# A three-layer GraphSAGE block: 32 of 40 edge tiles transposed by VectorE in 32x32 blocks

**Trace summary.** One profiled execution on the slowest core, in us unless ns is written; L12 is line 12 of the kernel. 1 busy time (PEld: TensorE's weight loads), 2 busy tenths in 40 slices (PEclk: granted clock), 3 DMA queues, 4 the chain that ended last, 5 costly groups with the idle time before them and its releaser, 6 DMA issues.

```text
span 1510.2 us, 21142 instructions
## 1 busy us (share of the span) xinstructions
PE 1499.4 (99%) x7265; PEld 1224.3 (81%) x7265; DVE 969.7 (64%) x2084; ACT 684.0 (45%) x1267; POOL 603.7 (40%) x532
## 2 busy tenths in 40 slices
PE   9999999999999999999999999999999999999999
PEld 7788888888888888888888888888888877888887
DVE  7999766556555686776565555568767746555552
ACT  5546552322323676776232232357677732232221
POOL 4764355666523000100444432334464463444221
PEclk9999999999999999999999999999999999999999
DMA  9999875555544888786654555489999984554535
GB/s 325 333 358 299 278 258 175 115 91 90 92 84 58 265 272 303 265 287 237 195 112 84 93 89 91 54 255 345 385 354 371 378 257 86 91 89 86 95 58 146
DMA packets 157734, 298.14 MB, mean 197 GB/s; under 512 B 21565, under 2 KB 21756, under 8 KB 157500
## 3 DMA queue, kind: packets, MB, share of 16 engines
q1 hardware_dynamic: 93180, 169.02, 32.6%
q0 software_dynamic: 29744, 64.57, 24.8%
q10 hardware_dynamic: 34704, 63.19, 11.4%
HBM read 136.54 MB, written 160.08 MB: 196 GB/s over the span
## 4 chain that ended last, share of the span: by engine, by line
PE 97%; DMA 1%; issue 1%; SPq 0%; DVE 0%; POOL 0%; ACT 0%
PE bank L758 14%; PE bank L760 14%; PE bank L759 14%; PE bank L746 10%; PE bank L850 7%; PE bank L848 7%; PE bank L849 7%; PE bank L828 7%; PE bank L827 7%; PE bank L829 7%; DMA rows_in<-x 0%; DMA residual<-x 0%; DMA rows_in<-node_x,sorted_src 0%; PE bank L791 0%; PE bank L810 0%
## 5 line engine op out<-in xcount | busy, mean ns | idle before, releaser
L758 PE MATMUL bank<-w_high,h_low 128*128 128x512 f32 x876 | 365.2, 417 | 0.0
L759 PE MATMUL bank<-w_low,h_high 128*128 128x512 f32 x876 | 346.1, 395 | 0.0
L760 PE MATMUL bank<-w_high,h_high 128*128 128x512 f32 x876 | 345.3, 394 | 0.0
L992 ACT ACTIVATE h_high<-h_pre 128x500 fp32r<-128x500 f32 x120 | 74.7, 622 | 450.0 <-DVE h_pre L1294 448.0
L610 POOL DMA_INDIRECT rows_in<-node_x,sorted_src x120 | 123.2, 1027 | 249.8 <-PE bank L746 173.8
L760 PEld LDWEIGHTS bank<-w_high,h_high 128*128 128x128 f32 x876 | 165.5, 189 | 39.9
L827 PE MATMUL bank<-xt_low,w_high 128*128 128x500 f32 x480 | 195.8, 408 | 1.8 <-issue 1.8
L848 PE MATMUL bank<-w_high,h_low 128*125 128x512 f32 x480 | 190.7, 397 | 0.0
L850 PE MATMUL bank<-w_high,h_high 128*125 128x512 f32 x480 | 190.0, 396 | 0.0
L759 PEld LDWEIGHTS bank<-w_low,h_high 128*128 128x128 f32 x876 | 165.4, 189 | 29.6
L849 PE MATMUL bank<-w_low,h_high 128*125 128x512 f32 x480 | 189.3, 394 | 0.0
(11 more groups left out here) (116 smaller groups left out, 2265.4 us busy)
## 6 DMA issues: line engine op xcount, KB each, us to landing
node_x<-xn ACTq DMA_DIRECT2D x237, 256.0 KB
rows_in<-node_z SPq DMA_DIRECT2D x158, 256.0 KB
node_z<-rows_out SPq DMA_DIRECT2D x142, 256.0 KB
out<-rows_out SPq DMA_DIRECT2D x79, 256.0 KB, 3.8
rows_in<-x SPq DMA_DIRECT2D x78, 256.0 KB
residual<-x SPq DMA_DIRECT2D x78, 256.0 KB, 5.3
rows_in<-node_x SPq DMA_DIRECT2D x24, 256.0 KB, 2.6
node_z<-bias_z SPq DMA_DIRECT2D x16, 256.0 KB
```

What stands on the lines that cost most here:

```text
L758: nc.tensor.matmul(psum, low[:, k, :], w_high("r", l)[:, k, :], start=(k == 0), stop=False)
L759: nc.tensor.matmul(psum, high[:, k, :], w_low("r", l)[:, k, :], start=False, stop=False)
L760: last = nc.tensor.matmul(psum, high[:, k, :], w_high("r", l)[:, k, :], start=False, stop=(k == K - 1))
```

**Old kernel.**

- median of 3 runs: 1505.55 us (1504.74 to 1506.71)
- span of the profiled execution: 1510.2 us
- TensorE matmul: 1499.4 us busy, 99%
- TensorE weight load: 1224.3 us, 81%
- VectorE: 969.7 us, 64%
- ScalarE: 684.0 us, 45%
- GpSimd: 603.7 us, 40%
- granted TensorE clock: 9 tenths or more in every slice
- an edge stage, 880 to 920 us: DMA share and rate: 0.52, 91 GB/s
- issue of one 256 KB transfer by SyncE, at 1002.41 us: 0.43 us

**Computes.**

```python
def _sage_conv(x, src, dst, Wp, bp, Wl, bl, Wr):
    h = jax.nn.relu(x @ Wp.T + bp)
    agg = jax.ops.segment_sum(h[src], dst, num_segments=N)
    cnt = jax.ops.segment_sum(jnp.ones((src.shape[0],), x.dtype), dst, num_segments=N)
    agg = agg / jnp.maximum(cnt, 1.0)[:, None]
    return agg @ Wl.T + bl + x @ Wr.T
...
h = jnp.maximum(_layernorm(x, axis=-1), 0.0)
x = x + _L0_gnn_ref(h, edge_index, ...)
```

**Change tried.** The first eight edge tiles of a layer are turned on TensorE as before. For the other 32, SyncE issues 16 transfers for each group of four tiles, from `rows_in` to `quads`: partition quadrant q and column quarter a go to partition quadrant a. Each transfer moves 32 partitions by 4 tiles by 128 floats (64 KB, runs of 512 bytes). VectorE then transposes each tile of `quads` in 32x32 blocks into one of two buffers (`edge_turned`, which takes two slots of `xn`), and the high and low parts are read from there instead of from PSUM. A feature's chunk of the contraction is now its number modulo 4 (step 4) instead of its number divided by 128, so Wp is loaded with four adjacent rows in each partition, and gain and shift have a second copy in that order. `quads` takes the memory of `held`, two groups deep. The ring's slots come free when the quads of their group have landed. The diff, cut to its core:

```diff
+PE_TURNS = 8
+BLOCK = 32
+QUADS = 4
...
+        quads = held.rearrange("p (b i) (q c) -> p b i q c", i=GROUP, q=QUADS)
+        edge_turned = xn[:, 0:2, :].rearrange("p s (k c) -> p s k c", k=K)
...
+        def quads_loaded(l, g):
+            first = PE_TURNS // GROUP
+            return QUADS * QUADS * DMA * (l * (GROUPS - first) // 2 + (g - first) // 2 + 1)
+
+        def blocks_turned_until(l, t):
+            return l * (EDGE_TILES - PE_TURNS) + t - PE_TURNS
...
-        def edge_turns_beside(s):
-
-            first = s + 2 * GROUP
-            if s < GROUP:
-                return [[first, first + 1], [first + 1], [first + 1], []][s]
-            return [first] if first < EDGE_TILES else []
+        def edge_xt_beside(s):
+            return [s + PE_TURNS] if s + PE_TURNS < EDGE_TILES else []
...
             def load_b(m, l):
-                sp.dma_start(stage[:], weights[l]["W" + m].rearrange("(k p) n -> p k n", p=P)
-                             ).then_inc(b_loaded, DMA)
+                w = weights[l]["W" + m]
+                w = w.rearrange("(p k) n -> p k n", k=K) if m == "p" else w.rearrange("(k p) n -> p k n", p=P)
+                sp.dma_start(stage[:], w).then_inc(b_loaded, DMA)
...
+            def load_quads(l, g):
+
+                slots = (g * GROUP) % IN_RING
+                for i in range(GROUP):
+                    sp.wait_ge(e_gathered[slots + i], edge_dma(l, g * GROUP + i, IN_RING))
+                if (g - 2) * GROUP >= PE_TURNS:
+                    sp.wait_ge(e_block_turned, blocks_turned_until(l, (g - 1) * GROUP))
+                elif l == 0:
+                    sp.wait_ge(placed, EDGE_TILES)
+                else:
+                    sp.wait_ge(late_added, LATE * l)
+                    sp.wait_ge(e_block_turned, blocks_turned_until(l, PE_TURNS))
+                for a in range(QUADS):
+                    for q in range(QUADS):
+                        sp.dma_start(quads[a * BLOCK:(a + 1) * BLOCK, g % 2, :, q, :],
+                                     rows_in[q * BLOCK:(q + 1) * BLOCK, slots:slots + GROUP, a * P:(a + 1) * P]
+                                     ).then_inc(e_quads_loaded[g % 2], DMA)
...
+                for g in (2, 3):
+                    load_quads(l, g)
...
+                for g in range(4, GROUPS):
+                    load_quads(l, g)
                 all_xn_stored(sp, l)
                 for j in range(LATE):
                     t = product_count[l] + j
-                    sp.wait_ge(turned, edge_no_of(l, EDGE_TILES - IN_RING + j) + 1)
+                    last = (EDGE_TILES - IN_RING + j) // GROUP
+                    sp.wait_ge(e_quads_loaded[last % 2], quads_loaded(l, last))
                     sp.dma_start(rows_in[:, j, :], node_x[t * P:(t + 1) * P, :]).then_inc(late_loaded[j], DMA)
...
-                if t >= IN_RING:
-                    pool.wait_ge(turned, edge_no_of(l, t - IN_RING) + 1)
+                before = t - IN_RING
+                if 0 <= before < PE_TURNS:
+                    pool.wait_ge(turned, edge_turn_no(l, before) + 1)
+                elif before >= PE_TURNS:
+                    pool.wait_ge(e_quads_loaded[before // GROUP % 2], quads_loaded(l, before // GROUP))
...
+            def by_feature_step(rows):
+                return rows.rearrange("p (c k) -> p k c", k=K)
...
-                turn(rows_in[:, t % IN_RING, :], edge_no_of(l, t))
+                turn(by_feature_step(rows_in[:, t % IN_RING, :]), edge_turn_no(l, t))
...
-                    for t in edge_turns_beside(s):
-                        edge_turn(l, t)
...
+                g = t // GROUP
+                if t < PE_TURNS:
+                    c = edge_turn_no(l, t)
+                    act.wait_ge(turned, c + 1)
+                    turned_x = bank[c % 2][:].rearrange("p (k m) -> p k m", k=K)
+                else:
+                    act.wait_ge(e_block_turned, blocks_turned_until(l, t + 1))
+                    turned_x = edge_turned[:, t % 2]
...
+            def block_turn(l, t):
+
+                g, i = t // GROUP, t % GROUP
+                if t == PE_TURNS:
+                    all_xn_stored(dve, l)
+                    dve.wait_ge(turned, node_turn_no(l, product_count[l]))
+                if i == 0:
+                    dve.wait_ge(e_quads_loaded[g % 2], quads_loaded(l, g))
+                V.transpose(edge_turned[:, t % 2].rearrange("p k (q j) -> p q k j", q=QUADS),
+                            quads[:, g % 2, i].rearrange("p q (i k) -> p q k i", k=K)).then_inc(e_block_turned, 1)
...
+                block_turn(l, PE_TURNS)
                 for s in range(EDGE_TILES):
                     g, i = s // GROUP, s % GROUP
-                    for t in edge_turns_beside(s):
+                    for t in edge_xt_beside(s):
+                        if t + 1 < EDGE_TILES:
+                            block_turn(l, t + 1)
                         edge_xt_low(l, t)
```

More of the change, by code:

```diff
@@ L124, in sage_kernel @@
         shift = sb("shift", [P, K], F32)
+        gain_p = sb("gain_p", [P, K], F32)
+        shift_p_of = sb("shift_p_of", [P, K], F32)
         shift_sum = sb("shift_sum", [P, D], F32)
@@ L271, in sage_kernel @@
         e_gathered = sems("e_gathered", IN_RING)
+        e_quads_loaded = sems("e_quads_loaded", 2)
+        e_block_turned = sem("e_block_turned")
         e_projected = sem("e_projected")
@@ L345, in late_no_of, with pe_turns_until, node_turn_no, edge_turn_no @@
             return turned_until(l) + product_count[l] + EDGE_TILES + j
+        def pe_turns_until(l):
+            return sum(product_count[i] + PE_TURNS + late_count[i] for i in range(l))
+        def node_turn_no(l, n):
+            return pe_turns_until(l) + n
+        def edge_turn_no(l, t):
+            assert t < PE_TURNS
+            return pe_turns_until(l) + product_count[l] + t
+        def late_turn_no(l, j):
+            return pe_turns_until(l) + product_count[l] + PE_TURNS + j
+        xt_no_of_turn = []
+        for l in range(LAYERS):
+            xt_no_of_turn += [node_no(l, n) for n in range(product_count[l])]
+            xt_no_of_turn += [edge_no_of(l, t) for t in range(PE_TURNS)]
+            xt_no_of_turn += [late_no_of(l, j) for j in range(late_count[l])]
+        def quads_loaded(l, g):
[3 more added lines that the diff above has]
+            return l * (EDGE_TILES - PE_TURNS) + t - PE_TURNS
         def node_dma(l, u, ring):
@@ L467, in _ @@
                     all_added(sp, EDGE_TILES * l)
-                    sp.wait_ge(turned, late_no_of(l - 1, LATE - 1) + 1)
+                    sp.wait_ge(turned, late_turn_no(l - 1, LATE - 1) + 1)
                     for u in range(IN_RING):
@@ L536, in _ @@
                     load_r(l + 1)
-                    for buf, name in ((gain, "g"), (shift, "be")):
+                    for buf, name in ((gain, "g"), (shift, "be"), (gain_p, "gp"), (shift_p_of, "bep")):
                         sp.dma_start(buf[:], weights[l + 1][name]).then_inc(affine_loaded, DMA)
@@ L556, in _ @@
                 t = product_count[LAYERS - 1] + j
-                sp.wait_ge(turned, late_no_of(LAYERS - 1, j) + 1)
+                sp.wait_ge(turned, late_turn_no(LAYERS - 1, j) + 1)
                 sp.dma_start(rows_in[:, j, :], out[t * P:(t + 1) * P, :]).then_inc(end_loaded[j], DMA)
@@ L743, in turn, with by_feature_block @@
                 if c >= 2:
-                    pe.wait_ge(xt_low_done, c - 1)
+                    pe.wait_ge(xt_low_done, xt_no_of_turn[c - 2] + 1)
                 for k in range(K):
-                    last = nc.tensor.transpose(bank[c % 2][:, k * P:(k + 1) * P], rows[:, k * P:(k + 1) * P], ident[:])
+                    last = nc.tensor.transpose(bank[c % 2][:, k * P:(k + 1) * P], rows[:, k, :], ident[:])
                 last.then_inc(turned, 1)
+            def by_feature_block(rows):
+                return rows.rearrange("p (k c) -> p k c", k=K)
+            def by_feature_step(rows):
+                return rows.rearrange("p (c k) -> p k c", k=K)
             def node_turn(l, t):
@@ L751, in node_turn @@
                 pe.wait_ge(n_xn, l * NODE_TILES + u + 1)
-                turn(xn[:, u % XN_RING, :], node_no(l, t))
+                turn(by_feature_block(xn[:, u % XN_RING, :]), node_turn_no(l, t))
             def r_product(l, high, low, psum, done):
@@ L774, in late_turn @@
                 pe.wait_ge(late_loaded[j], DMA * (l + 1))
-                turn(rows_in[:, j, :], late_no_of(l, j))
+                turn(by_feature_block(rows_in[:, j, :]), late_turn_no(l, j))
             def late_product(l, j):
@@ L907, in high_r @@
                 if l:
-                    act.wait_ge(affine_loaded, 2 * DMA * l)
+                    act.wait_ge(affine_loaded, 4 * DMA * l)
                     act.wait_ge(e_projected, EDGE_TILES * l)
@@ L917, in high_p @@
                 S.activation(w_high("p", l)[:, k, :], stage[:, k, :], ACT.Identity,
```

(45 more changed lines are left out.)

**Estimate beforehand.** The prediction took TensorE to bound the kernel everywhere. From 1505.5 us it took 40 us for the removed turns and added 5 us for first exchanges and busier DMA queues: 1470 us, range 1462 to 1492 us.

**Outcome.** Run time went down by 2.8%.

The kernel after takes 1464.29 us (1463.27 to 1464.45, four runs) against 1505.51 us (1504.74 to 1506.71, four runs): a ratio of 0.9724, 95% interval 0.971 to 0.9738, or 41.2 us less.

A forecast was written before the change was run, and what follows sets the result against it.

The forecast's parts named there:

- The gain from the turns: TensorE's chain: 96 tile turns of 0.42 us each come off the end, 40 us removed.
- the cost of the exchange: Each layer's first exchange follows closely on its gathers; 5 us allowed for that and busier DMA queues.
- two prices, of the block turn and of the exchange's issues: Edge stage: 0.7 us a block turn on VectorE; 16 issues of about 0.43 us, 7 us a group.
- VectorE's step would fit into TensorE's 5.5 us: Edge stage: VectorE's 3.3 us, 0.7 us wait and 0.7 us block turn make 4.7 us, within 5.5 us.
- The feared case: Block turn with strided operands costs 2.4 us; VectorE's step 6.4 against 5.9 us, about 1552 us; chance of slower 0.13.
- The step that failed: Whole kernel: only the 40 us removed from TensorE and the 5 us allowance change the time.

**Why the total came out close, and which step of the prediction failed.**

The main cause of the 41.2 us is that TensorE, which is busy 99% of the time and sets the end, no longer does 96 tile turns (transposes of an edge tile). With these turns put back as transposes that nothing reads, and everything else of the change left in place, the kernel took 1502.44 us instead of 1464.29: 38.2 us, 0.40 us a turn, and the first two edge stages were again as long as before the change, 238.6 us.

The measured parts make up the total: 1505.5 - 38.2 (turns) - 6.1 (place of buffers in SBUF, below) + 3.7 (what the exchange and the block turns cost) = 1464.9 us, against 1464.3 measured. With the other measurement of the place of buffers, 3.5 us, the sum is 1467.5 us.

That the forecast of 1470 us came within 6 us is in part luck. The gain from the turns was put about 2 us too high and the cost of the exchange about 1 us too high, and these two nearly cancel; a gain that the prediction did not have at all makes up the rest; and two prices, of the block turn and of the exchange's issues, were too low by more than a third and did no harm only because the other engines had that much room.

- **The turns would come off the end at 0.42 us each, 40 us in all.** Right: 38.2 us. The price came from the share of the chain that ended last, which counts a turn as it stands between the products. The 272 ns of a single transpose, times four, would have given 1.09 us, too much, since transposes overlap: four of them in a row span 0.60 us in the trace of the kernel before.

- **VectorE's step would fit into TensorE's 5.5 us.** Right in the conclusion, wrong in the size. The block turn was put at 0.7 us because it reads as many elements as a subtraction of 0.68 us; it takes 1.09 us. VectorE's step then had 0.6 us to spare instead of the 0.8 that the sum gave (5.5 - 4.7). The margin shrank by less than the error of 0.4 us because the sum added whole durations, while in the trace the next instruction starts a little before the last one ends (the low part 1.03 us after the start of the 1.09 us turn): VectorE's step without its wait for TensorE is 5.53 - 0.61 = 4.92 us, where the sum with 1.09 us would give 5.1. As foreseen, the low part no longer waits for a turn of the same step. With the block turn done twice VectorE became the limit at 5.82 us a step and the kernel took 1503.54 us. The feared case, a turn as costly as two scans (2.4 us), did not come, but its mechanism is real. It was priced too high: two turns take 2.15 us, and 0.25 us more in each of 96 steps would be an estimated 24 us on top of 1503.5, so 1528 us, slower than before but not the 1552 us that were reckoned for it (96 x 0.5 us on 1505.5 make 1553.5). The Trainium skill ("VectorE: DVE Perf Modes", section "The three transpose paths") says that VectorE transposes 32x32 blocks only, and lists 311 ns for a 128x128 of bf16. By that page four of them would be an estimated 1.24 us; the 1.09 us measured here for four 128x128 of fp32 decides.

- **The exchange, the transfers that regroup four tiles' rows within SBUF before the block turns, would be hidden, but for 5 us.** Right in kind, though the 5 us were an allowance and not worked out: cutting the exchange and the block turns to a sixteenth made the kernel 3.7 us faster, so that is about all they cost. The trace shows where most of it falls: in the last layer SyncE waits up to 4.6 us for gathered rows and issues the first transfer 6.6 us after the edge stage begins, where it was 2.7 us in the second layer. VectorE then waits 4.18 us for that exchange, and TensorE pays 1.76 us for it later. The price of an issue was too low: 16 issues were put at 7 us for a group, but the first 32 of the second layer took 21.9 us, so 11 us for a group, and the DMA share of the busy part rose to 0.77. It is still inside a group period of 22 us.

- **The step that failed: nothing but TensorE's removed work and these costs moves the time.** The prediction had no term for the node stages, in which a layer's nodes are normalized and multiplied by Wr. Their work did not change, yet they became 6.6 us shorter in the profiled executions. The cause is where buffers lie in SBUF. The kernel before, with nothing added but two unused buffers of 16 bytes a partition at the place where the change declares its two, took 1499.49 us, 6.1 us less. The kernel after with the two declared last took 1467.83 us, 3.5 us more. In both pairs two of the three matmul lines of that product have means of 414 and 390 or 391 ns with the two buffers at that place and of 417 and 394 ns without, 876 matmuls each. So of the 41.2 us, 3.5 to 6.1 are not the change's idea at all.

Shown are the worth of the turns, the cost of what replaced them, and that moving the two declarations moves the node stages. Not shown is which buffer's place matters, nor why. The Trainium skill ("SBUF — State Buffer", section "Operand start alignment") asks that an operand start at a multiple of its element size. Moving fp32 buffers by 16-byte declarations keeps that, so what the runs show is a difference of pace among places that all satisfy it.

**What to carry to other kernels.**

When TensorE is busy without a gap, work moved off it can be worth its price in the chain (0.40 us a turn here, against 0.42 read from the chain), as long as the engine that takes it over keeps a margin in each step. Work out that engine's step with its waits, and do not price a new kind of instruction by its element count alone (1.09 us here, where a subtraction of nearly as many elements takes 0.68). Compare the stages that a change does not touch as well: if they move, a control with only the new declarations tells how much of the gain comes from where buffers lie.

**What the runs showed of the hardware that was not expected.**

- The place of buffers moved the pace of matmuls by about 1%: two 16-byte declarations, behind the weights' buffers and ahead of the activations', brought the mean of two matmul lines from 417 and 394 to 414 and 390 ns and the kernel from 1505.6 to 1499.5 us, at a granted clock of 1.00 in the windows of the first two layers in both.
- VectorE's 32x32 block transposes of 512 fp32 elements a partition, read at a step of 16 bytes, take 1.09 us; subtractions of 500 elements take 0.68 us with the turned tile in PSUM and 0.64 us with it in SBUF. The memory alone does not explain that: the subtraction for h, with all its operands in SBUF, takes 0.68 us too.
- 32 transfers of 64 KB in runs of 512 bytes within SBUF took SyncE 21.9 us to issue, 0.68 us each, where a 256 KB load in the kernel before took 0.43 us.
